# One RK4 sweep over all time steps: the end of p formed in PSUM, an fp16 change added there, and y begun earlier

## The edit

In words: `p`'s end is no longer formed on VectorE. Its PSUM bank gets, beside the RK4 terms (moved partly to stage two), p itself by an fp32 product with a scaled identity; ScalarE forms what lies over and under the clamp by two relus, and three further products per half take off the next p and the two excesses; ScalarE copies the result to `p_miss`. `change` is fp16 and is added to the spread bank by TensorE instead of to `y` by VectorE. Both rounds sum into one bank. The spread uses 7 products of 128 columns for each set in place of 4 of 256. The first four `y` instructions stand in stage one (k = 0) of the sweep. The 16 warm-up products after stage four are gone.

```diff
-                stay_warm(WARM_PATH)
-                pe.wait_ge(p_miss_ready, NB)
-                for j in range(CELL):
-                    m = t.matmul(p_sums, eye_brief[:], middle(p_miss, 1 + j), start=j == 0, stop=j == CELL - 1)
+                        own_p = sums[h][1][:].rearrange("p c t -> p (c t)")
+                        for of, scale in P_PARTS[k]:
+                            pe.wait_ge(own_ready[h], P_READY[of] + 1)
+                            t.matmul(own_p, own_eye[scale][:], own_of[of][:, h].rearrange("p c t -> p (c t)"), ...)
                         if k == STAGES - 1:
-                            for of, scale in P_TERMS:
...
+                            t.matmul(sums[h][1][:], kept_eye[:], p[:, :, steps(h)], ...).then_inc(p_turned[h], 1)
+                for h in range(NB):
+                    pe.wait_ge(p_beyond_ready[h], 2)
+                    t.matmul(sums[h][1][:], next_eye[:], p[:, :, after(h)], ...)
+                    t.matmul(own_p, over_eye[:], p_over[:, h]...)
+                    t.matmul(own_p, under_eye[:], p_under[:, h]...).then_inc(p_off_ready[h], 1)
+                for h in range(NB):
+                    pe.wait_ge(p_miss_ready, h + 1)
+                    for j in range(CELL):
+                        m = t.matmul(p_sums[:, :, h * CELLS // NB:(h + 1) * CELLS // NB], eye_brief[:], middle(p_miss, h * TB + 1 + j, CELLS // NB), ...)
                 m.then_inc(p_summed, 1)
+                pe.wait_ge(change_ready, 1)
+                for b, cs in sets:
+                    t.matmul(spread[b], eye_brief[:], change[:, cs, 1:], start=True, stop=False, skip_group_check=True)
                 for i in range(ROUNDS):
...
-                    pe.wait_ge(p_pair_ready, 1)
-                    t.matmul(cell_sums[i], eye_brief[:], p_pair[:], start=False, stop=True).then_inc(turned, 1)
-                pe.wait_ge(steps_ready, 2)
...
+                    if i == 0:
+                        pe.wait_ge(p_pair_ready, 1)
+                        m = t.matmul(cell_sums, eye_brief[:], p_pair[:], ...)
+                    m.then_inc(turned, 1)
+                pe.wait_ge(cell_change_ready, ROUNDS)
                 for b, cs in sets:
-                    t.matmul(to, eye_brief[:], begin.to_broadcast([P, count, CELL]), start=True, stop=False)
-                    for i in range(4):
...
+                    t.matmul(to, eye_brief[:], by_run(cell_change[1], b).to_broadcast([P, *to.shape[1:]]), ...)
+                pe.wait_ge(steps_ready, 1)
+                for b, cs in sets:
+                    some = by_run(step_brief, b).to_broadcast([P, *to.shape[1:3], CELL // RUN])
+                    for r in range(RUN):
+                        t.matmul(to[:, :, :, r::RUN], share_eye[r + 1][:], some, ...)
+                    for g in range(1, CELL // RUN):
+                        m = t.matmul(to[:, :, :, g * RUN:(g + 1) * RUN], share_eye[g * RUN][:], some, ...)
                     m.then_inc(spread_ready, 1)
@@ ScalarE
-                            a.activation(p_end[:, h], p[:, :, steps(h)], ACT.Copy, scale=P_KEPT).then_inc(p_part_ready[h], 1)
+                for h in range(NB):
+                    act.wait_ge(p_turned[h], 1)
+                    a.activation(p_over[:, h], sums[h][1][:], ACT.Relu, scale=P_PSUM, bias=over_bias[:, 0:1]).then_inc(p_beyond_ready[h], 1)
+                    a.activation(p_under[:, h], sums[h][1][:], ACT.Relu, scale=-P_PSUM, bias=under_bias[:, 0:1]).then_inc(p_beyond_ready[h], 1)
+                for h in range(NB):
+                    act.wait_ge(p_off_ready[h], 1)
+                    a.activation(p_miss[:, :, after(h)], sums[h][1][:], ACT.Copy, scale=P_PSUM).then_inc(p_miss_ready, 1)
@@ VectorE
-            def end_p(h):      # three 128 x 512 instructions for each half
...
+                    if k == 0:
+                        dve.wait_ge(y_free, 1)
+                        for c in range(NC):
+                            m = v.scalar_tensor_tensor(y[:, c], drive[:, c], bias_t[:, c:c + 1], q[:, c, 1:], ALU.subtract, ALU.add)
+                        m.then_inc(y_begun, 1)
                 for h in range(NB):
-                    if h:
-                        for done in range(NB):
-                            end_p(done)
                     couple(STAGES - 1, h)
...
-                for c in range(NC):
-                    m = v.scalar_tensor_tensor(y[:, c], drive[:, c], bias_t[:, c:c + 1], q[:, c, 1:], ALU.subtract, ALU.add)
-                v.tensor_tensor(seen_more[:], seen_more[:], seen[:], ALU.add).then_inc(seen_more_ready, 1)
-                for b, cs in sets:
-                    v.tensor_tensor(y[:, cs], y[:, cs], change[:, cs, 1:], ALU.add).then_inc(y_begun, 1)
-                axpy(begin_brief[:], cell_step[:], 1.0 / CELL, cell_change[1][:, :, :CELLS]).then_inc(steps_ready, 1)
@@ GpSimd, at the start
+            for to, scale in ((kept_eye, P_STAY), (next_eye, -1.0 / P_PSUM), (over_eye, -1.0 / P_PSUM), (under_eye, 1.0 / P_PSUM)):
+                e = g.tensor_scalar(to[:], eye[:], scale, None, ALU.mult)
```

More of the change, by code:

```diff
@@ L55 @@
 OWN_UNIT = 1.0 / OWN_SCALE
-OWN_TERMS = {1: [("q", -OWN_UNIT), ("p", 1.0)],
-             2: [("q", OWN_UNIT), ("q", P_BACK * OWN_UNIT), ("p", -P_BACK), (1, -OWN_UNIT)],
-             3: [("p", 1.0), ("p", -P_BACK + 2.0 * P_BACK * P_BACK), ("q", -P_BACK * (1.0 + 2.0 * P_BACK) * OWN_UNIT),
+OWN_TERMS = {1: [("q", -OWN_UNIT), ("p", OWN_UNIT)],
+             2: [("q", OWN_UNIT), ("q", P_BACK * OWN_UNIT), ("p", -P_BACK * OWN_UNIT), (1, -OWN_UNIT)],
+             3: [("p", OWN_UNIT), ("p", (-P_BACK + 2.0 * P_BACK * P_BACK) * OWN_UNIT), ("q", -P_BACK * (1.0 + 2.0 * P_BACK) * OWN_UNIT),
                  (1, OWN_UNIT), (1, 2.0 * P_BACK * OWN_UNIT), (2, -2.0 * OWN_UNIT)]}
@@ L84 @@
 P_PSUM = P_SIXTH / (P_REACH * OWN_SCALE)
+P_STAY = float(round(P_KEPT / P_PSUM))
+P_TERMS = [("p", (P_KEPT / P_PSUM - P_STAY) / (P_BACK * OWN_SCALE))] + P_TERMS
+P_READY = {"p": 1, "q": 1, 1: 2, 2: 3, 3: 4}
+P_PARTS = {1: [], 2: [term for term in P_TERMS if term[0] in ("p", "q", 1)], 3: [term for term in P_TERMS if term[0] in (2, 3)]}
 OWN_SCALES = sorted({scale for terms in (*OWN_TERMS.values(), P_TERMS) for _, scale in terms})
@@ L91 @@
 HALF_MAX = 60000.0
-WARM_UP, WARM_PATH = 11, 16
+WARM_UP = 11
 SWEEP_BOUND = 1e-2
@@ L103 @@
 ROUNDS = 2
+RUN = 4
+SHARES = (1, 2, 3, 4, 8, 12)
 def program(nc, x, x_pairs, cond_of, bias, coupling, identity, out):
@@ L137, in program @@
         eye_brief = sb("eye_brief", [P, P], BF16)
-        share_eye = [sb(f"share_eye{i}", [P, P], BF16) for i in range(4)]
+        share_eye = {of: sb(f"share_eye{of}", [P, P], BF16) for of in SHARES}
         ones = sb("ones", [P, P])
@@ L168, in program @@
         tanh_step = sb("tanh_step", [P, NB, NC, TB], FP16)
-        own_of = {of: sb(f"own_{of}", [P, NB, NC, TB], BF16 if of == "p" else FP16) for of in ("q", "p", 1, 2, 3)}
+        own_of = {of: sb(f"own_{of}", [P, NB, NC, TB], FP16) for of in ("q", "p", 1, 2, 3)}
         own_eye = {scale: sb(f"own_eye{i}", [P, P], BF16) for i, scale in enumerate(OWN_SCALES)}
-        p_end, q_end = (blocks(n) for n in ("p_end", "q_end"))
+        q_end = blocks("q_end")
+        p_over, p_under = (sb(n, [P, NB, NC, TB], BF16) for n in ("p_over", "p_under"))
+        kept_eye, next_eye = (sb(n, [P, P]) for n in ("kept_eye", "next_eye"))
+        over_eye, under_eye = (sb(n, [P, P], BF16) for n in ("over_eye", "under_eye"))
+        over_bias, under_bias = (sb(n, [P, 1]) for n in ("over_bias", "under_bias"))
         tanh_square = sb("tanh_square", [P, NC, T])
@@ L175, in program @@
         p_miss = sb("p_miss", [P, NC, T + 1], BF16)
-        change, p_change = (sb(n, [P, NC, T + 1]) for n in ("change", "p_change"))
+        change = sb("change", [P, NC, T + 1], FP16)
+        p_change = sb("p_change", [P, NC, T + 1])
         cell_growth, cell_felt, p_cell_kept, p_cell_felt, p_cell = (sb(n, [P, NC, CELLS + 1]) for n in (
             "cell_growth", "cell_felt", "p_cell_kept", "p_cell_felt", "p_cell"))
[L181 to L184, removed]
+        cell_change = [sb(f"cell_change{i}", [P, NC, CELLS + 1], FP16 if i == ROUNDS - 1 else FP32) for i in range(ROUNDS)]
+        half_cell_growth, seen, seen_more = (sb(n, [P, NC, CELLS]) for n in ("half_cell_growth", "seen", "seen_more"))
+        turn, p_pair = (sb(n, [P, NC, CELLS], BF16) for n in ("turn", "p_pair"))
+        step_brief = sb("step_brief", [P, NC, CELLS], FP16)
         norm_tmp = sb("norm_tmp", [P, NC, T])
@@ L195, in program @@
         spread = [sums[0][b][:].rearrange("p c t -> p (c t)").rearrange("p (c t) -> p c t", t=T) for b in range(SETS)]
-        cell_sums = [mixed[h][:].rearrange("p c t -> p (c t)")[:, :NC * CELLS].rearrange("p (c k) -> p c k", k=CELLS) for h in range(NB)]
+        cell_sums = mixed[0][:].rearrange("p c t -> p (c t)")[:, :NC * CELLS].rearrange("p (c k) -> p c k", k=CELLS)
         last_sums = ps("last_sums", [P, 512])
@@ L259, in program @@
```

(112 more changed lines are left out.)

## What the kernel has to compute

```python
N, T = 512, 256                      # neurons, time steps; 8 batch elements
def _derivative(q, p, drive, coupling, bias):
    i_couple = jnp.tanh(q) @ coupling.T
    dq = q - q ** 3 / 3.0 - p + drive + i_couple + bias
    dp = EPSILON * (q + ALPHA - BETA * p)
    return (dq, dp)
# _rk4_step: four stages of _derivative, DT = 0.01, then
#   q_next = clip(q + DT/6 (dq1 + 2 dq2 + 2 dq3 + dq4), -20, 20); p_next likewise
x = x + _L0_cond_ref(x, cond_2048, 1, 1)      # linear interpolation between rows of x
x = x + _L1_cond_ref(cond_2048, cond_2048, x, coupling, bias)   # lax.scan of _rk4_step over T, q0 = p0 = cond; returns every q
```

## Where the time went without the edit

| what | value |
|---|---|
| median of 3 runs | 101.49 us (101.12 to 101.64) |
| profiled execution, its own time | 101.76 us |
| its span on the slowest core (core 6) | 99.6 us; all cores 97.7 to 99.6 us |
| busy, share of the span | TensorE 63%, VectorE 65%, ScalarE 41%, GpSimd 11% |
| granted TensorE clock, 55 to 82.1 us | 1.00 of full |
| granted TensorE clock, 48 to 51 us and from 84.7 us to 96 us | 0.50 of full |
| 60 to 71 us (11 us): busy | TensorE 7.18 us, VectorE 10.43 us, ScalarE 8.09 us |
| 78.5 to 82.1 us (3.6 us): busy | VectorE 3.46 us, ScalarE 0 us |
| one fp32 product of 512 columns with the identity (L557), full clock | 0.88 us |
| one product of 512 columns with 16-bit operands (L565, L577), full clock | one ends each 0.21 us |
| one 128 x 512 pass of ScalarE (L406) | 613 ns |
| one 128 x 256 `y` instruction of VectorE (L860) | 476 ns |

### Its profile

The page is one execution under the profiler, slowest core; times in us unless marked ns, Lnnn a source line. Parts: engine busy times, 40 slices in busy tenths (PEclk is TensorE's granted clock), DMA queues, the critical chain, the costliest instruction groups (busy, mean ns, idle before and its releaser), DMA issues.

```text
span 99.6 us, 1678 instructions; the slowest of 8 cores (97.7 to 99.6 us)
## 1 busy us (share of the span) xinstructions
PE 62.9 (63%) x583; PEld 49.2 (49%) x583; DVE 65.0 (65%) x174; ACT 41.0 (41%) x107; POOL 11.4 (11%) x46
## 2 busy tenths in 40 slices
PE   5941000486889899800699998667699998022750
PEld 5930000266758787500699875434266787012320
DVE  0553179955255551779930668999679999999260
ACT  3940173032423706843950397589734000352000
POOL 7678960000000000000000000000000000000000
PEclk9998555555699999999556999999999999555555
DMA  1799820000000000000000000000000000000022
GB/s 27 28 348 314 258 105 0 0 3 7 3 0 0 0 7 0 0 0 0 0 0 7 0 0 0 0 0 0 0 0 10 0 0 0 0 0 0 0 105 105
DMA packets 1479, 3.31 MB, mean 33 GB/s; under 512 B 448, under 2 KB 576, under 8 KB 1344
## 3 DMA queue, kind: packets, MB, share of 16 engines
q1 hardware_dynamic: 864, 2.16, 7.9%
q0 software_dynamic: 320, 1.05, 3.6%
q10 hardware_dynamic: 288, 0.00, 0.1%
HBM read 2.69 MB, written 0.52 MB: 32 GB/s over the span
## 4 chain that ended last, share of the span: by engine, by line
DVE 26%; PE 15%; issue 7%; ACT 2%; DVEq 0%; ACTq 0%
PE sums L554 10%; DVE cubic L781 3%; DVE tanh_step L777 3%; DVE point L652 3%; DVE change L834 2%; PE sums L607 2%; ACT tanh_q L402 2%; PE sums L557 2%; DVE y L860 1%; DVE p_end L652 1%; DVE q_end L652 1%; DVE mean L652 1%; DVE y L873 1%; PE sums L602 1%; DVE p_end L795 1%
## 5 line engine op out<-in xcount | busy, mean ns | idle before, releaser
L554 PE MATMUL sums<-tanh_q,coup 128*128 128x128 f32 x64 | 10.2, 335 | 6.0 <-ACT tanh_q L402 6.0
L554 PEld LDWEIGHTS sums<-tanh_q,coup 128*128 128x128 f32 x64 | 10.0, 249 | 6.7 <-ACT tanh_q L402 6.2
L527 PE MATMUL sums<-tanh_z,coup_half 128*128 128x16 f16 (+3 forms) x96 | 4.2, 188 | 8.9 <-DVE coup_half L697 8.5
L443 PE MATMUL unread<-ones 128*128 128x128 f32 x54 | 8.8, 337 | 1.1 <-POOL ones L623 1.1
L443 PEld LDWEIGHTS unread<-ones 128*128 128x128 f32 x54 | 8.5, 248 | 1.3 <-POOL ones L623 1.1
L527 PEld LDWEIGHTS sums<-tanh_z,coup_half 128*128 128x128 f16 x96 | 3.9, 103 | 9.8 <-DVE coup_half L697 8.7
L355 ACT ACTIVATE tanh_z<-sums 128x128 f16<-128x128 f32 (+2 forms) x8 | 2.3, 288 | 14.9 <-PE sums L451 14.8
L402 ACT ACTIVATE tanh_q<-point 128x512 f32<-128x512 f32 x6 | 3.8, 630 | 9.7 <-DVE point L805 5.7
L570 PEld LDWEIGHTS sums<-tanh_step,coup_half 128*128 128x128 f16 x96 | 5.5, 98 | 3.3 <-DVE tanh_step L777 2.8
L720 DVE TENSOR_TENSOR_SCAN p_z<-keep_z,p_from_z,mixed 128x32 f16<-128x32 f32 (+2 forms) x16 | 3.3, 270 | 5.9 <-PE mixed L451 5.9
L570 PE MATMUL sums<-tanh_step,coup_half 128*128 128x128 f16 x96 | 6.4, 219 | 1.0 <-DVE tanh_step L777 1.0
(11 more groups left out here) (159 smaller groups left out, 155.1 us busy)
## 6 DMA issues: line engine op xcount, KB each, us to landing
coup<-coupling SPq DMA_DIRECT2D x1, 1024.0 KB
x_t<-x SPq DMA_DIRECT2D x2, 256.0 KB
out<-y SPq DMA_DIRECT2D x2, 256.0 KB, 2.0
eye<-identity SPq DMA_DIRECT2D x1, 64.0 KB, 2.4
pair_x<-x_pairs,row POOLq DMA_INDIRECT x4, 7.6
start<-cond_of ACTq DMA_DIRECT2D x1, 2.0 KB, 2.1
bias_t<-bias ACTq DMA_DIRECT2D x1, 2.0 KB
```

The source lines that it names most:

```text
L443: t.matmul(unread[:], ones[:], ones[:], start=True, stop=True)
L527: t.matmul(sums_of(m, b)[:, c - cs.start], coup_half[:, j, P * c:P * (c + 1)], own["tanh"][:, j], start=r == 0 and c == j == 0, stop=False ...
L554: t.matmul(into[:, c], coup[:, j, P * c:P * (c + 1)], tanh_q[0][:, h, j], start=c == j == 0, stop=False)
```

## On the chip

| | before | after |
|---|---|---|
| median (range) of 4 runs | 101.56 us (101.12 to 102.04) | 96.38 us (96.09 to 97.27) |
| profiled execution, its own time | 101.76 us | 97.27 us |
| its span on the slowest core | 99.6 us (core 6) | 94.9 us (core 7) |
| all cores | 97.7 to 99.6 us | 92.5 to 94.9 us |

The account below looks back on a forecast made before the run. VectorE was taken to bound the kernel from stage two of the sweep until the spread, then TensorE at half clock. 3.6 + 1.2 + 0.8 + 1.1 = 6.7 us, less 0.4 us, gave 95.2 us, range 93.8 to 96.8 us.

Parts of the forecast that it names:

- 0.4 us of reserve: Taken off the 6.7 us sum of gains, for a late p_miss and more GpSimd work at the start.
- the end of p: Six VectorE passes on the chain from 78.55 to 82.12 us leave it: about 3.6 us gained.
- The cell sums of p end about when the first turn is ready: TensorE's 2.04 us of cell sums should end near 83 us; p may cost a few tenths.
- The first y instructions cost nothing in stage one and 1.2 us in round one: 1.9 us of y move into VectorE's 4.92 us stage one wait; first cell_felt some 1.2 us sooner.
- Round two loses 0.8 us: In round two, 1.28 us of y hiding a 0.65 us answer and a 0.26 us seen_more add go: 0.8 us.
- The spread gains 1.1 us, from an earlier start, 896 columns in place of 1024 and overlap: Spread after the last scan: 0.3 us earlier start, fewer columns per set, overlapping the step; about 1.1 us less, half clock.
- It would end slower if the cell sums of p came some 7 us late: Slower case: fp32 products and copies delay p_summed, round one waits, about 102.5 us; chance of slower 0.02.
- The added GpSimd work at the start: More GpSimd work at the kernel's start, covered with a late p_miss by 0.4 us taken off the gain.

## Afterwards

### Why the prediction was right, and where it missed

The forecast was 95.2 us, from a sum of 6.7 us less 0.4 us of reserve; 96.38 us was measured, in the range. The direction and the mechanism held, one term was badly mis-sized.

The main cause of the gain is that the end of p left VectorE. Six VectorE passes stood between the two ends of q; without them the stretch from the first end of q to the scan fell from 7.27 to 3.68 us, and with the end of p put back on VectorE, and nothing else, the kernel took 100.05 us instead of 96.38 us. The forecast had said 3.6 us, from 78.55 to 82.12 us on the chain of waits before.

- "The cell sums of p end about when the first turn is ready" (`turn` is VectorE's request to TensorE in each round, and `cell_felt` takes the answer): right at full clock, and with almost no slack. On core 3, which stands for the six cores at full clock, their last product ended at 82.6 us where `turn` ended at 82.68 us. With the clamp of p left out (its relus on ScalarE and its four products on TensorE) the cell sums ended 1.3 us ahead of `turn`, not 0.1 us, and neither the stretch behind `turn` (1.31 us) nor the time (96.71 us) got shorter. On the two cores granted 0.81 of the clock the same work came 2.1 us late; the forecast had a few tenths for that.
- "The first y instructions cost nothing in stage one and 1.2 us in round one": right. With them alone put back in round one, the stretch to the first `cell_felt` grew by 1.20 us and the kernel took 97.7 us. The forecast's 1.9 us for the four, four times 476 ns, is a little high: they overlap and took 1.67 us together.
- "Round two loses 0.8 us": nearly. 0.68 us went. The forecast's own terms, 1.28 - 0.65 + 0.26, add up to 0.9 us. The passes that add the change to `y`, put back alone, cost 0.43 us in the trace (97.0 us), and a `seen_more` addition costs 0.26 us. TensorE's answer hid behind them; with its hand-overs it takes 0.95 us from the start of `turn` to `cell_felt`, of which VectorE now waits 0.69 us.
- "The spread gains 1.1 us, from an earlier start, 896 columns in place of 1024 and overlap": this is the step that failed. It gained 0.30 us. The start came 0.53 us sooner, more than the 0.3 us that I gave it, but the products for a set got slower, 1.17 us against 1.06 us. Columns were counted as if each cost the same. Those written to every fourth step cost double: with the same products written in unbroken runs, and nothing else changed, a set took 0.74 us at half clock and not 1.17 us. The lost 2 x 0.43 = 0.86 us is about the gap between 1.1 and 0.30 us; with unbroken runs the last stretch was 1.16 us shorter than before (3.18 against 4.34 us). The fewer columns are a small part of that, 2 x 128 at 0.11 us for 128, or 0.21 us. The price could be read before: of the four products of 256 columns that a set took at half clock, the first, which wrote every second step, started 0.42 us ahead of the next one on core 3, and the three that wrote runs of two, four and eight steps took 0.21 us each. The old spread so paid for one interleaved product of 256 columns in a set, and the new one pays for four of 128. The Trainium skill, "SBUF — State Buffer", section "Door 1: The DMA port swizzle", says that PSUM has 8-byte lines and that any access pattern there which isn't contiguous slows matmuls. The trace agrees for single fp32 elements 8 or 16 bytes apart, with a factor of two, and differs for runs of two elements and more with gaps between them, which cost nothing extra here.
- "It would end slower if the cell sums of p came some 7 us late": they came 2.1 us late at most. 7 us on top of 95.2 us would be 102.2 us, and not the 102.5 us of the forecast.
- The added GpSimd work at the start shows no cost: its busy time rose from 11.4 to 16.6 us, but VectorE's clamp of the guess came at 45.0 to 46.1 us on all cores, against 44.9 to 46.0 us before.

From the first end of q on, the stretches of core 3 got 5.7 us shorter, and the medians differ by 5.2 us. The median core of the two profiled executions gained 5.7 us as well (99.05 to 93.35 us), so the remainder of 0.5 us lies in how far the slowest core stands above the median: 0.55 us in that execution before, 0.55 to 1.55 us in the five after. What sets that distance isn't settled. Part of it is the stretch from the clamp of the guess to the first `point`, which took 8.5 to 9.8 us before and 8.5 to 10.1 us after, by when each core's clock came back from half to full: after, it was 10.1 us on core 0 with a mean clock of 0.74 from 52 to 57 us, and 8.8 us on core 4 with 1.00.

### What to carry to other kernels

Work that stands in the middle of the order of the engine that limits the kernel is worth its full time if its result isn't needed soon and the engines that take it over end before the point where the result is used; compare the two also at a lower clock, since here the slack was 0.1 us at full clock, and at 0.81 of it the result came 2.1 us late. Filler placed behind a request to another engine costs its length less the answer's time, and nothing in a longer wait elsewhere. When products are regrouped to save columns, look at the step of the output in PSUM, not only at the number of columns: the interleaved writes cost 0.86 us here, and the fewer columns saved 0.21 us.

### What the runs showed of the hardware

- A product whose output stepped by four fp32 elements took twice the time of one with runs of four: at half clock (1.2 GHz) products of 128 columns started 0.21 us apart, not 0.11 us. A step of two elements doubled the time too (0.42 us for 256 columns), and runs of two, four or eight elements with gaps of the same length did not (0.21 us).
- The sixteen cell sum products of 64 columns read bf16 elements 32 bytes apart and took 2.04 us before; as thirty-two of 32 columns they took 2.11 us. So their time goes by elements and not by products, and it is far above that of unbroken columns: these 1024 took over 2 us, where 512 unbroken ones took 0.21 us at the same full clock. Whether the step of the operand or something else in these products sets it wasn't tried.
- In the changed kernel and the five made from it, all cores at full clock agreed within 0.05 us in each stretch from the first `point` to the second `cell_felt` where the work was the same, while the spans of the cores of one execution spread by 1.1 to 2.2 us. The spread comes from the stretch up to the clamp of the guess (45.0 to 46.1 us after) and from the one behind it, in which TensorE's clock comes back from half to full (8.5 to 10.1 us after).
